# Four routing groups of four tiles, block weights in three parts, and a reworked last norm in a decoder layer with 16 experts

### What is the reference?

```python
x = _layernorm(x + attn(x))                      # causal, 16 heads, x is (2, 1024, 256)
x = _layernorm(x + xattn(x, ctx, ctx, mask))     # cross attention to 64 context rows
# experts, on xt = x.reshape(2048, 256): E = 16, TOPK = 4, INTER = 128, float32
scores = sigmoid(xt @ gate_w.T)
_, idx = lax.top_k(scores + gate_b, TOPK)
w = take_along_axis(scores, idx); w = 2.5 * w / w.sum()
comb[t, idx[t]] += w
for e in range(E):
    y += comb[:, e] * (silu_and_mul(xt @ w13[e].T) @ w2[e].T)
y += silu_and_mul(xt @ w13_s.T) @ w2_s.T         # shared expert
x = _layernorm(x + y)
```

### Which lines change?

Routing is in four groups of four tiles (before seven, of 2, 4, 2, 2, 2, 2, 2). The first block table is still made from twelve tiles, now the first three groups, and its place in the loop is later. The combine weights and destination rows of four blocks are computed in three parts, at three successive blocks, where they were computed at one. The ring of block outputs has 16 places instead of 8. In the last norm there are five rounds (4, 4, 4, 2, 2 tiles) instead of four, each tile has its own statistics, and each half of a load has its own semaphore; for the first round VectorE adds two of the four lines and TensorE the other two.

```diff
-YB = 8
+YB = 16
...
-GROUPS = (2, 4, 2, 2, 2, 2, 2)
+GROUPS = (4, 4, 4, 4)
...
-EARLY = 5
+EARLY = 3
...
-SHARED_STEPS = (("G", 3, 0), ("G", 4, 1), ("G", 4, 2), ("G", 5, 3), ("E", 5, 0), ("B", 5, 0), ("E", 6, 1), ("D", 6, 0),
-                ("U", 7, 0), ("D", 7, 1), ("A", 7, 0), ("A", 8, 1), ("G", 8, 4), ("G", 9, 5), ("E", 10, 2), ("G", 10, 6),
-                ("G", 10, 7), ("D", 11, 2), ("E", 11, 3), ("A", 11, 2))
+SHARED_STEPS = (("G", 3, 0), ("G", 4, 1), ("G", 5, 2), ("G", 5, 3), ("E", 5, 0), ("D", 6, 0), ("E", 6, 1), ("A", 6, 0),
+                ("D", 7, 1), ("A", 7, 1), ("B", 7, 0), ("G", 8, 4), ("G", 8, 5), ("G", 9, 6), ("G", 9, 7), ("E", 10, 2),
+                ("D", 10, 2), ("U", 11, 0), ("E", 11, 3), ("A", 11, 2))
...
+        late = on_mem[:, 0:240]
+        st3 = late[:, 0:96].rearrange("p (t n) -> p t n", t=NT)
+        mv3 = late[:, 96:128].rearrange("p (t n) -> p t n", t=NT)
+        ve3, rstd3, nmr3 = (late[:, 128 + 16 * i:144 + 16 * i] for i in range(3))
+        root = late[:, 176:240].rearrange("p (i t) -> p i t", t=NT)
...
-        ld_acc = [sem(f"ld_acc{c}") for c in range(4)]
+        ld_acc = [[sem(f"ld_acc{c}_{u}") for u in range(2)] for c in range(5)]
...
+        ADDS = ((0, 4), (4, 4), (8, 4), (12, 2), (14, 2))
+        STATS_END = [3 * LN3_BASE + sum(2 * n + 1 for _, n in ADDS[:c + 1]) for c in range(len(ADDS))]
...
-            for c in range(4):
+            for c, (t, n) in enumerate(ADDS):
                 for u in range(2):
-                    sp.dma_start(accb[:, 2 * u:2 * u + 2, 4 * c:4 * c + 4, :],
+                    sp.dma_start(accb[:, 2 * u:2 * u + 2, t:t + n, :],
                                  sums_of[0:TOPK * T].rearrange("(k p j) d -> p k j d", k=TOPK, p=P)
-                                 [:, 2 * u:2 * u + 2, 4 * c:4 * c + 4, :]).then_inc(ld_acc[c], 16)
+                                 [:, 2 * u:2 * u + 2, t:t + n, :]).then_inc(ld_acc[c][u], 16)
             for t in range(NT):
...
-            for c in range(4):
-                act.wait_ge(ln_chain, 3 * LN3_BASE + 9 * c + 9)
-                wait(act, ln_shift, NT + c)
-                nc.scalar.activation(root[:, 0, :], ve[:], ACT.Sqrt).then_inc(ln_root, 1)
+            for c, (t, n) in enumerate(ADDS):
+                last = c == len(ADDS) - 1
+                act.wait_ge(ln_chain, STATS_END[c])
+                nc.scalar.activation(root[:, 0, t:t + n], ve3[:, t:t + n], ACT.Sqrt).then_inc(ln_root, 1)
                 act.wait_ge(ln_shift, NT + c + 1)
-                for i in range(4 if c < 3 else 2):
-                    nc.scalar.activation(x[:, 4 * c + i, :], x[:, 4 * c + i, :], ACT.Identity, bias=nmr[:, i:i + 1],
-                                         scale=rstd[:, i:i + 1]).then_inc(ln_done, 1)
+                for i in range(t, t + n - last):
+                    nc.scalar.activation(x[:, i, :], x[:, i, :], ACT.Identity, bias=nmr3[:, i:i + 1],
+                                         scale=rstd3[:, i:i + 1]).then_inc(ln_done, 1)
...
+            def block_weights(g, part):
+
+                if part == 0 and XB4 * g in (0, NB1):
                     blocks = slice(0, NB1) if g == 0 else slice(NB1, NBK + 1)
                     dve.wait_ge(rows_in, 16 if g == 0 else 32)
                     link(nc.vector.tensor_scalar(own[:, blocks], ohb[:, blocks, E], bcol_kept, None, ALU.add))
                 n = min(XB4, NBK - XB4 * g)
-                for b in range(XB4 * g, XB4 * g + n):
-                    dve.wait_ge(xb_in[b % XB], 16 * (b // XB + 1))
                 at, blocks = XB4 * g % XB, slice(XB4 * g, XB4 * g + n)
-                link(nc.vector.tensor_tensor(ctmp[:, 0:n], xblk[:, at:at + n, D:D + E], ohb[:, blocks, 0:E], ALU.mult))
-                link(nc.vector.reduce_sum(cblk[:, blocks], ctmp[:, 0:n], axis=AX.X))
-                link(nc.vector.tensor_tensor(later[:, 0:n], xblk[:, at:at + n, D + E:D + E + TOPK],
-                                             own[:, blocks].unsqueeze(2).to_broadcast([P, n, TOPK]), ALU.is_gt))
-                link(nc.vector.reduce_sum(place[:, 0:n], later[:, 0:n], axis=AX.X))
-                nc.vector.scalar_tensor_tensor(idxs[:, blocks], place[:, 0:n], float(T), xblk[:, at:at + n, XR - 1],
-                                               ALU.mult, ALU.add).then_inc(c_ready, 1)
-
-            def add_kept(t):
-
-                q = max(q for q in range(NGR) if FIRST[q] <= t)
-                dve.wait_ge(scattered[q], 16 * TOPK * GROUPS[q])
-                dve.wait_ge(y_moved, (t - 8) // 2 + 1)
-                nc.vector.tensor_tensor(x[:, t, :], kept_y[t // 4 - 2][:, t % 4, :], x[:, t, :], ALU.add).then_inc(y_added, 1)
+                if part == 0:
+                    for b in range(XB4 * g, XB4 * g + n):
+                        dve.wait_ge(xb_in[b % XB], 16 * (b // XB + 1))
+                    link(nc.vector.tensor_tensor(ctmp[:, 0:n], xblk[:, at:at + n, D:D + E], ohb[:, blocks, 0:E], ALU.mult))
+                    link(nc.vector.reduce_sum(cblk[:, blocks], ctmp[:, 0:n], axis=AX.X))
+                if part == 1:
+                    link(nc.vector.tensor_tensor(later[:, 0:n], xblk[:, at:at + n, D + E:D + E + TOPK],
+                                                 own[:, blocks].unsqueeze(2).to_broadcast([P, n, TOPK]), ALU.is_gt))
+                    link(nc.vector.reduce_sum(place[:, 0:n], later[:, 0:n], axis=AX.X))
+                if part == 2:
+                    nc.vector.scalar_tensor_tensor(idxs[:, blocks], place[:, 0:n], float(T), xblk[:, at:at + n, XR - 1],
+                                                   ALU.mult, ALU.add).then_inc(c_ready, 1)
...
-                    if b % XB4 == XB4 - 1 or b == NBK - 1:
-                        block_weights(b // XB4)
+                    if b % XB4:
+                        block_weights(b // XB4, b % XB4 - 1)
+                    if b == NBK - 1 and b % XB4 < 3:
+                        block_weights(b // XB4, 2)
...
+            added = [0]
+
+            def add_own(c):
+
+                t, n = ADDS[c]
+                for k in (2, 3) if c == 0 else (0,):
+                    if k in (0, 2):
+                        dve.wait_ge(ld_acc[c][k // 2], 16)
+                        dve.wait_ge(y_added, t + n)
+                    else:
+                        dve.wait_ge(acc_in, added[0])
+                    nc.vector.tensor_tensor(x[:, t:t + n], x[:, t:t + n], accb[:, k, t:t + n], ALU.add).then_inc(acc_in, 1)
+                    added[0] += 1
+
+            def add_sums(c):
+
+                t, n = ADDS[c]
+                dve.wait_ge(acc_in, added[0])
                 dve.wait_ge(acc_sum, c + 1)
+                nc.vector.tensor_tensor(x[:, t:t + n].rearrange("p (u t) d -> p u t d", t=2),
+                                        x[:, t:t + n].rearrange("p (u t) d -> p u t d", t=2),
+                                        ps[:, t // 2:(t + n) // 2, :].rearrange("p u (t d) -> p u t d", t=2),
                                         ALU.add).then_inc(acc_in, 1)
+                added[0] += 1
 
             def block_stats(c):
+
+                t, n = ADDS[c]
+                base = STATS_END[c] - 2 * n - 1
+                dve.wait_ge(acc_in, added[0])
+                for i in range(n):
+                    nc.vector.bn_stats(st3[:, t + i, :], x[:, t + i, :]).then_inc(ln_chain, 1)
+                for i in range(n):
                     dve.wait_ge(ln_chain, base + i + 1)
+                    nc.vector.bn_aggr(mv3[:, t + i, :], st3[:, t + i, :]).then_inc(ln_chain, 1)
+                dve.wait_ge(ln_chain, base + 2 * n)
+                nc.vector.tensor_scalar(ve3[:, t:t + n], mv3[:, t:t + n, 1], EPS, None, ALU.add).then_inc(ln_chain, 1)
...
             def block_norm(c):
+
+                t, n = ADDS[c]
+                some = slice(t, t + n)
                 dve.wait_ge(ln_root, c + 1)
-                wait(dve, ln_done, LN3_BASE + 4 * c)
...
-            add_blocks(0)
-            for c in range(4):
+            add_own(0)
+            add_sums(0)
+            block_stats(0)
+            for c in range(1, len(ADDS)):
+                add_own(c)
+                block_norm(c - 1)
+                add_sums(c)
                 block_stats(c)
-                if c < 3:
-                    add_blocks(c + 1)
-                block_norm(c)
-            dve.wait_ge(ln_done, LN3_BASE + 14)
-            for i in range(2, 4):
-                nc.vector.tensor_scalar(x[:, 12 + i, :], x[:, 12 + i, :], mv[:, i, 0:1], rstd[:, i:i + 1],
-                                        ALU.subtract, ALU.mult).then_inc(ln_done, 1)
+            block_norm(len(ADDS) - 1)
+            dve.wait_ge(ln_done, LN3_BASE + NT - 1)
+            nc.vector.tensor_scalar(x[:, NT - 1, :], x[:, NT - 1, :], mv3[:, NT - 1, 0:1], rstd3[:, NT - 1:NT],
+                                    ALU.subtract, ALU.mult).then_inc(ln_done, 1)
...
+            for c, (t, n) in enumerate(ADDS):
+                lines = (0, 1) if c == 0 else (1, 2, 3)
```

(76 more changed lines are left out.)

### What did one profiled run look like?

One profiled execution on the slowest core, in us unless ns is written; L12 is line 12 of the kernel. 1 busy time (PEld: TensorE's weight loads), 2 busy tenths in 40 slices (PEclk: granted clock), 3 DMA queues, 4 the chain that ended last, 5 costly groups with the idle time before them and its releaser, 6 DMA issues.

```text
span 707.0 us, 12944 instructions
## 1 busy us (share of the span) xinstructions
PE 607.7 (86%) x3869; PEld 375.5 (53%) x3869; DVE 480.0 (68%) x1313; ACT 363.5 (51%) x745; POOL 324.2 (46%) x397
## 2 busy tenths in 40 slices
PE   6968899999999999898799899988678888988290
PEld 3533534434343343254457676776567888878140
DVE  1359888788887887039658867865777777777155
ACT  1312266676666767744555454342356666666113
POOL 8413313133441532544875453775675555555200
PEclk9979999999999999999999988978899999999696
DMA  5669696154262500009400010222457854544672
GB/s 167 146 161 161 138 257 93 31 81 87 40 94 45 65 20 17 20 12 345 173 1 1 9 58 25 80 106 74 121 175 224 242 175 146 179 142 137 247 288 89
DMA packets 50545, 82.63 MB, mean 117 GB/s; under 512 B 11776, under 2 KB 29568, under 8 KB 50176
## 3 DMA queue, kind: packets, MB, share of 16 engines
q1 hardware_dynamic: 43616, 62.38, 35.4%
q0 software_dynamic: 6864, 19.44, 7.5%
HBM read 53.50 MB, written 32.48 MB: 122 GB/s over the span
## 4 chain that ended last, share of the span: by engine, by line
PE 56%; DVE 22%; issue 7%; ACT 5%; DMA 5%; POOL 4%; SPq 1%; DVEq 0%; ACTq 0%; POOLq 0%
PE ps L1414 9%; PE ps L1390 8%; PE ps L1373 7%; PE ps L1684 6%; DVE neg_max L910 5%; PE ps L1707 4%; PE ps L1428 3%; PE ps L1599 2%; PE ps L1580 2%; POOL expert_slots L708 2%; PE ps L1378 2%; PE ps L1663 2%; PE ps L1721 2%; PE ps L1616 1%; DVE ln_stats L980 1%
## 5 line engine op out<-in xcount | busy, mean ns | idle before, releaser
L910 DVE TENSOR_REDUCE neg_max<-ps 128x1 f32<-128x512 f32 (+3 forms) x304 | 181.8, 655 | 45.2 <-PE ps L1378 28.9
L745 ACT ACTIVATE temps<-ps 128x1024 f32<-128x1024 f32 (+1 forms) x192 | 147.5, 812 | 78.4 <-PE ps L1390 78.4
L633 POOL TENSOR_SCALAR_AFFINE_SELECT temps<-temps 128x256 f32<-128x256 f32 x128 | 52.2, 411 | 148.5 <-ACT temps L745 147.5
L1373 PE MATMUL ps<-stacks 96*128 96x512 bf16 (+3 forms) x384 | 105.4, 331 | 13.3 <-DMA stacks<-qk_parts 6.9
L715 POOL DMA_INDIRECT expert_outputs<-x_T,w_o_xqkv x79 | 75.8, 959 | 56.6 <-DVE x_T L1308 36.2
L1390 PE MATMUL ps<-stacks 99*128 99x512 bf16 (+3 forms) x384 | 93.3, 328 | 3.3 <-DMA stacks<-m_rows 1.8
L1414 PE MATMUL ps<-temps,v_group 128*32 128x512 f32 (+3 forms) x768 | 81.8, 497 | 1.6 <-POOL temps L633 1.0
L708 POOL DMA_INDIRECT expert_slots<-x_tok,w_o_xqkv x64 | 64.2, 1003 | 19.1 <-issue 17.2
L1684 PE MATMUL ps<-w_split,block_x 128*128 x474 | 70.0, 283 | 0.8 <-DVE block_x L1278 0.8
L1390 PEld LDWEIGHTS ps<-stacks 99*128 99x128 bf16 x384 | 26.9, 97 | 75.4 <-ACT temps L745 49.5
L1373 PEld LDWEIGHTS ps<-stacks 96*128 96x128 bf16 x384 | 37.2, 98 | 50.8 <-DVE neg_max L910 20.5
(11 more groups left out here) (214 smaller groups left out, 1122.4 us busy)
## 6 DMA issues: line engine op xcount, KB each, us to landing
stacks<-qk_parts SPq DMA_DIRECT2D x96, 128.0 KB, 5.7
v_group<-expert_slots SPq DMA_DIRECT2D x79, 138.5 KB
expert_parts<-expert_outputs SPq DMA_DIRECT2D x8, 1024.0 KB, 12.4
qk_parts<-temps SPq DMA_DIRECT2D x8, 768.0 KB, 4.1
w_raw<-in_w SPq DMA_DIRECT2D x4, 1024.0 KB, 10.4
expert_slots<-in_pad SPq DMA_DIRECT2D x16, 138.5 KB
expert_slots<-in_pad SPq DMA_DIRECT2D x1, 2077.5 KB
x_T<-in_xT SPq DMA_DIRECT2D x4, 512.0 KB, 7.8
```

Source lines behind the costliest of these rows:

```text
L633: nc.gpsimd.affine_select(diag, diag, [[0, 2], [1, P]], ALU.is_ge, zero, base=0, channel_multiplier=-1).then_inc(b_cut, 1)
L745: nc.scalar.activation(pt[:, n % 4, :, 0:w], ps[:, 2 + 2 * (n % 2):4 + 2 * (n % 2), 0:w], ACT.Exp, scale=SCALE).then_inc(b_exp, 1)
L910: nc.vector.tensor_reduce(nmx[:, c, h0:h0 + nh, i], ps[:, A_BANKS[n % 3], 0:w * nh].rearrange("p (h k) -> p h k", h=nh), axis=AX.X, op=ALU ...
L1373: last = nc.tensor.matmul(ps[:, A_BANKS[n % 3], w * s:w * s + w], qs[0:KR, ua, h0 + s, P * i:P * i + P], ks[0:KR, ua, h0 + s, CH * c:CH * ...
```

### What were the times without the change?

| what | value |
|---|---|
| time, median of 3 (lowest to highest) | 708.54 us (706.88 to 710.35) |
| the profiled execution: its own time, its span | 708.76 us, 707.0 us |
| busy over the span: PE, DVE, ACT, POOL | 607.7, 480.0, 363.5, 324.2 us |
| stretch 480 to 500 us (end of cross attention): PE, DVE busy | 11.79, 11.78 us of 20 |
| stretch 532 to 580 us (blocks): PE, DVE busy | 42.71, 35.30 us of 48 |
| stretch 580 to 653 us (blocks): PE, DVE busy | 64.77, 53.18 us of 73 |
| stretch 669 to 707 us (last sums and norm): PE, DVE, ACT busy | 21.91, 20.20, 8.14 us of 38 |
| scatters of token rows on POOL (L708) | 64, median 0.960 us each, first start 404.3, last 525.6 us |
| last indirect store of a block output, start | 658.01 us |
| loading the expert sums, issue from 660.56 us | first add of them at 668.49 us |

### What was expected?

It took three stretches by what ends their waits, with TensorE's busy time in the blocks as a floor 11% below. Gains of 5 + 6 + 10 = 21 us gave 688 us, range 679 to 698 us.

### Did it help?

Run time went down by 3.4%.

The kernel after took 682.71 us (680.46 to 686.84, 10 runs) against 706.81 us (704.43 to 712.41, 10 runs): ratio 0.9655, 95% interval 0.9622 to 0.9688, or 24.1 us. The profiled run of after took 680.96 us with a span of 679.2 us. It is one of its faster runs, and the profiled run of before one of its slower ones, so the two traces differ by 27.8 us.

What follows compares the result with a forecast made beforehand.

Steps and rivals of the forecast that it cites:

- Cross attention, 5 us from VectorE's order: Late cross attention: VectorE's order counts; moving the first table and grouping routing saves 5 us, not 8, given little later slack.
- The table ahead of the last tile: Late cross attention: first block table holds VectorE until the last tile's residual add, 4.8 us that goes when moved behind.
- the saved routing instructions: Late cross attention: chained routing instructions of three groups go, about 16 each at 0.2 us, some in front of tiles.
- What the late table and scatters give back: Before the first block: late table leaves little slack, last four tiles routed at once, sixteen scatters follow; 5 us, not 8.
- the larger ring would cover the late scatters: Block outputs: sixteen scatters follow late, but the larger ring covers the later block outputs; no separate size given.
- Blocks, 6 us: Blocks: weights lose about 1 us in every four blocks; three short parts hide half, 6 us over 79 blocks.
- Behind the blocks, 10 us from the wait for ScalarE: Last norm: each round's statistics wait 2.14 us for ScalarE over a shared buffer; without it the part gains 10 us.
- 20 + 3 us of VectorE from 668.5 us: Last norm: VectorE's 20 us plus some 3 us run nearly without a gap from 668.5 us, ending near 697, not 707.
- The strongest way to the other side: First block load held back some 10 us and output ring waiting on sixteen scatters: ends at 713 us; slower given 0.02.

Runs made afterwards that it cites:

- the old routing: The kernel after with seven routing groups, first table from five of them and the old step order, all cross attention as before: 690.29 us, ratio 0.9760.

### Why was the prediction right, and which terms were mis-sized?

The prediction was 688 us (679 to 698), by 5 us in late cross attention, 6 in the blocks and 10 behind them; the kernel took 682.71 us, 24.1 us less than before. No single part is the main cause of that: three gains of like size add up. With all of cross attention put back as before, the kernel after lost 7.6 us. The block weights in three parts alone made the kernel before 7.3 us faster. The part behind the blocks took 40.5 us instead of 49.0. Together 23.4 us, two of the terms from medians and one from the traces.

- *Cross attention, 5 us from VectorE's order.* The step that failed is that the stretch was priced by VectorE's work alone. The table ahead of the last tile was sized right: with the old order of steps that tile came 4.8 us later and the kernel took 3.7 us more. What was left out is GpSimd, which runs the norm's power of each tile behind six row scatters, 8.15 us a tile. With seven groups these scatters fill its queue from tile 10 to 14 (23 of them start there), and that stretch took 32.5 us; with four groups it has 16 and took 27.6 us; with seven groups and two scatters a step it has 16 and took 28.5 us. So grouping gave 5 us there by taking scatters out of the tiles' way, and the saved routing instructions little: up to tile 10 it was 0.9 us. In kernel time, of the 7.6 us that all of cross attention is worth, the order of steps is 3.7 and the grouping 3.9 us. The chain of waits of before had shown it: GpSimd's scatters stood on it from 434.8 to 461 us.
- *What the late table and scatters give back.* Named, and not priced. From the last tile to the first product it took 26.2 us instead of 23.6 with the old routing. That the larger ring would cover the late scatters was right: with 8 places the output of block 8 waited 3.60 us for the first store, and the kernel took 3.7 us more.
- *Blocks, 6 us.* Right in cause: 139.0 to 133.0 us, and with the weights at one block again 139.6 us. Five instructions of 1.0 us together stood between a block's operands and its last product; split, two do. The size came right by luck: 1 us in each of 20 groups of four blocks, half of it hidden, is 10 us and not 6. Half was hidden at the place itself, 3.29 us for two blocks instead of 3.78, but another block of the four then took 1.54 us instead of about 1.4.
- *Behind the blocks, 10 us from the wait for ScalarE.* Right in direction, mis-sized, and the cause was named too narrowly. Before, the wait stood three times at 2.14 us, 6.4 us in all; and 20 + 3 us of VectorE from 668.5 us end at 691.5, so the forecast end at 697 holds 5.5 us that it did not name. With that wait put back alone, the part took 43.3 us, 2.8 more. Of the other 5.7 us of the 8.5, the traces give 3.8 to the first round: its statistics start 12.5 instead of 16.3 us after the first load was issued, as TensorE starts on half of the load and adds two lines instead of three. That leaves 1.9 us for the later rounds, of which the last two have two tiles each; no run undoes these two parts one by one. VectorE did not run without a gap either: it waited 2.20 us for TensorE's sums.
- *The strongest way to the other side*, a late first block load and a ring that makes the outputs wait: the first product came 13.3 us earlier, not later, and no output waited for one of the sixteen places. Of the 25 us from 688 to its 713 us, it priced only 10.

The Trainium skill, "DMA: Bandwidth & Descriptors", section "Anatomy of one DMA — SWDGE (gpsimd) path", fits a GpSimd DMA with 2.0 us and the bytes at 436 GB/s, an estimate of 2.3 us for a store of 131 KB. The traces agree with it as the shortest (2.4 us) and not as the usual: the median of the 79 stores was 2.8 us before and 3.4 us after, the longest 6.2 and 5.0 us.

### What carries over to other kernels?

Where a tile's own step waits in order behind bulk work on the same engine (here the norm's power behind six scatters), count that engine's time for each tile against the tile's pace, even if its share of the span is 46%: thinning or bunching the bulk work can be worth more than shortening the busiest engine. Small chained instructions cost what they delay, not what they take, and three short pieces at three blocks can hide where one long one can't. When work is bunched and put late, look at the first consumer of a ring behind it, and size the ring by the slow landing, not by the shortest.

### What did the runs show of the hardware?

The granted clock of TensorE made more of the spread than I had expected. The same code up to the blocks, in the kernel after and in three variants that change only what follows, took 132.3, 132.4, 132.3 and 135.8 us from tile 0 to the first product, at mean clocks of 0.94, 0.95, 0.95 and 0.91. The runs of the kernel after lie between 680.5 us at 0.969 and 686.8 us at 0.958 over the whole span.

In the windows of after (stretch, us, busy time of PE, PEld, DVE, ACT, POOL with their counts, then clock, DMA share, GB/s), the clock goes from its upper level (2.4 GHz) to its lower one (1.2 GHz) while PE is shown busy without a gap:

```profile
456.00:458.00 2.00, 2.00 (x21) 1.93 (x19) 1.34 (x5) 1.11 (x4) 1.44 (x2) 1.00 0.32 120
458.00:460.00 2.00, 2.00 (x19) 2.00 (x19) 0.00 (x0) 0.71 (x2) 1.67 (x3) 0.91 0.29 101
460.00:462.00 2.00, 2.00 (x12) 2.00 (x10) 0.82 (x3) 1.44 (x3) 1.50 (x3) 0.50 0.19 71
```

PE had been shown busy in full from 448 us on, by ends that are modelled. The Trainium skill, "TensorE: Matmul & The Clock Gate", section "HAM oscillation — how this bites in real kernels", names idle gaps of the engine as what brings the lower clock; the trace does not bear that out here, as no gap is shown in the 10 us ahead of this fall. Since the ends of matmuls are modelled, short gaps that are not shown stay possible, and why the clock falls there, no run here isolates. In the kernel before with four groups, and in the one with two scatters a step, single expert products took up to 562 and 578 ns, against 381 at most in the kernel after: there the lower clock reached into the blocks. With four groups alone the first four blocks took 7.83 us against 6.73 before, so it took back part of the earlier start.
